# Weighting gathered corners on VectorE in five unlinked pieces instead of two linked halves

### What does this kernel compute?

```python
off = conv2d(x, w_off, b_off, stride=1, pad=1)
off = off.reshape(n, 2, K * K, h, w).mean(axis=2)
...
warped = grid_sample_bilinear(x, gx, gy)
return conv2d(warped, w_conv, b_conv, stride=STRIDE, pad=K // 2)
...
# grid_sample_bilinear ends with
return corner(y0, x0, wy0 * wx0) + corner(y0, x1, wy0 * wx1) + corner(y1, x0, wy1 * wx0) + corner(y1, x1, wy1 * wx1)
...
x = x + _L0_conv_ref(_gn(x), L0_conv_w_off, L0_conv_b_off, L0_conv_w_conv, L0_conv_b_conv)
x = x + _L1_conv_ref(_gn(x), L1_conv_gamma, L1_conv_beta, L1_conv_w1, L1_conv_b1, L1_conv_w2, L1_conv_b2)
```

### Which lines change?

`weighted` takes one tile of 128 pixels (both images, 512 numbers in a partition) instead of half a band (1,280 numbers). It is called five times, and only the last call is linked. The five pieces read and write parts of `gat` that don't overlap.

```diff
-            def weighted(n, half):
-
-                u, b = n % 2, n % BANDS
-                if half == 0:
+            def weighted(n, t):
+
+                u, at = n % 2, n % BANDS * TILES
+                if t == 0:
                     v.wait_ge(gat_in[u], 16 * 2 * TILES * (n // 2 + 1))
-                g = gat[:, u].rearrange("p t i (k c) -> p (t i k) c", c=C)[:, 4 * TILES * half:4 * TILES * (half + 1)]
-                at = b * 2 * TILES + TILES * half
-                wb = wgt[:, at:at + TILES, :].rearrange("p t k -> p (t k)").unsqueeze(2).broadcast_to([P, 4 * TILES, C])
+                g = gat[:, u, t].rearrange("p i (k c) -> p (i k) c", c=C)
+                wb = wgt[:, 2 * (at + t):2 * (at + t + 1), :].rearrange("p t k -> p (t k)").unsqueeze(2).broadcast_to([P, 8, C])
                 return nc.vector.tensor_tensor(g, g, wb, ALU.mult)
...
                 if n is not None:
-                    link(weighted(n, 0))
-                    link(weighted(n, 1))
+                    for t in range(TILES):
+                        ins = weighted(n, t)
+                    link(ins)
```

### What did one profiled run look like?

One profiled execution on the slowest core, in us unless ns is written; L12 is line 12 of the kernel. 1 busy time (PEld: TensorE's weight loads), 2 busy tenths in 40 slices (PEclk: granted clock), 3 DMA queues, 4 the chain that ended last, 5 costly groups with the idle time before them and its releaser, 6 DMA issues. The chain is left out here.

```text
span 1246.6 us, 16973 instructions
## 1 busy us (share of the span) xinstructions
PE 745.0 (60%) x5663; PEld 431.3 (35%) x5663; DVE 741.8 (60%) x1702; ACT 430.4 (35%) x714; POOL 439.8 (35%) x417
## 2 busy tenths in 40 slices
PE   0621467577678778687756457774843866535514
PEld 0421344344345444344433243342423421131103
DVE  4242646665568967667776449785954655634353
ACT  0410312132225545345533304443431455414310
POOL 4005346567657447346543306675510000000000
PEclk9965578687768879788877658887775876756655
DMA  4582654344835444434533102333210001000100
GB/s 150 140 220 77 204 134 121 97 118 108 254 101 142 125 110 112 126 102 128 129 107 93 55 2 91 90 107 94 78 43 1 20 28 40 35 1 25 40 2 2
DMA packets 177610, 113.82 MB, mean 91 GB/s; under 512 B 156676, under 2 KB 157060, under 8 KB 177524
## 3 DMA queue, kind: packets, MB, share of 16 engines
q1 hardware_dynamic: 153716, 60.02, 18.1%
q0 software_dynamic: 19200, 52.45, 14.7%
q10 hardware_dynamic: 4608, 0.26, 0.2%
HBM read 67.42 MB, written 40.73 MB: 87 GB/s over the span
## 5 line engine op out<-in xcount | busy, mean ns | idle before, releaser
L499 POOL DMA_INDIRECT gat<-table,idx_i x400 | 426.1, 1065 | 467.4 <-DVE wsplit L848 281.9
L1324 PE MATMUL ps<-wring,conv_lhs 128*64 128x320 f16 (+1 forms) x2880 | 292.7, 346 | 60.3 <-issue 58.4
L1324 PEld LDWEIGHTS ps<-wring,conv_lhs 128*64 128x64 f16 x2880 | 189.0, 125 | 170.3 <-issue 124.7
L591 ACT ACTIVATE hid<-ps,b_gain 128x320 f32<-128x320 f32 x160 | 75.1, 520 | 210.4 <-issue 193.8
L1356 PE MATMUL ps<-d_band,cst 128*32 128x320 f32 x160 | 78.5, 582 | 76.1 <-ACT d_band L575 29.0
L832 DVE TENSOR_TENSOR gat<-gat,wgt 128x1280 f32<-128x1280 f32 x80 | 119.2, 1489 | 7.8 <-issue 4.6
L546 ACT ACTIVATE wsplit<-gat 128x640 f16<-128x640 f32 x40 | 29.4, 735 | 211.0 <-DVE gat L840 172.0
L1337 PE MATMUL ps<-xb,w_gain 64*128 64x320 f32 x320 | 90.3, 600 | 12.1 <-ACT hid L591 6.2
L782 DVE TENSOR_TENSOR zband<-ps,zband 64x640 f16<-64x640 f32 x40 | 33.2, 830 | 73.0 <-ACT zband L538 66.3
L1346 PE MATMUL ps<-hid,w_lhs 128*64 128x320 f32 x320 | 73.5, 544 | 2.0 <-DVE pos L792 1.4
L943 DVE TENSOR_TENSOR e_band<-ps,e_band 128x320 f32<-128x320 f32 x80 | 39.0, 488 | 53.7 <-PE ps L1346 48.1
(11 more groups left out here) (253 smaller groups left out, 1156.0 us busy)
## 6 DMA issues: line engine op xcount, KB each, us to landing
table<-tok SPq DMA_DIRECT2D x160, 160.0 KB
xb<-x SPq DMA_DIRECT2D x16, 800.0 KB, 6.6
y<-e_band SPq DMA_DIRECT2D x40, 320.0 KB
gat<-table,idx_i POOLq DMA_INDIRECT x400
xb<-zband SPq DMA_DIRECT2D x60, 35.0 KB
zmoved<-zband SPq DMA_DIRECT2D x60, 35.0 KB
sums<-m_band SPq DMA_DIRECT2D x120, 5.0 KB
wrep<-sums SPq DMA_DIRECT2D x12, 50.0 KB
```

The costliest lines, as they stand in the source:

```text
L499: pool.indirect_dma_start(gat[:, u, t, im, :], None, tables[q][:, :], bass.IndirectOffsetOnAxis(ap=idx_i[:, b * TILES + t, im:im + 1], axi ...
L591: ins = nc.scalar.activation(hid[:, k, im, :], ps[:, TWO + im, 0:CPX], ACT.Relu, bias=b1_gain[:, q % 2, im:im + 1])
L1324: ins = nc.tensor.matmul(ps[im * C:(im + 1) * C, CONV + k, lo * W:hi * W], conv_lhs[:, a, t, :], wring[:, im, first - 1 + dy + lo:first - ...
```

### How long did it take before?

| | |
|---|---|
| time, median of 3 runs | 1236.15 us (1230.01 to 1247.53) |
| profiled execution | 1248.47 us, its span 1246.6 us |
| VectorE busy | 741.8 us (60%) |
| TensorE matmuls busy | 745.0 us (60%) |
| ScalarE busy | 430.4 us (35%) |
| GpSimd busy | 439.8 us (35%) |
| L832, the product, 80 instructions | 119.2 us, 1489 ns each |
| L836, L840, L848 beside it | 59.7 us for L836; the other two about 0.82 us in each band |

### Faster or slower?

The edit cost 3.8% of the run time.

The kernel after takes 1287.9 us (median of 10 runs) against 1242.18 us for the kernel before in its 10 runs: a ratio of 1.0379, 95% interval 1.033 to 1.0429. It is slower by 46 us. Ratios are taken over the fast runs of both kernels alone, so they differ a little from the quotient of the medians.

What follows compares the result with a forecast made beforehand. The prediction took VectorE as busy for most of each slot, with waits for TensorE's offsets hiding the extra 0.13 us in 23 slots. The other 17 add 2 us, GpSimd nothing: 1238 us, 8 times in 10 between 1224 and 1253.

Steps and rivals of the forecast that it cites:

- The length of the product: VectorE's product, opening its slot: five pieces take 4 x 0.61 + 0.69 = 3.13 us, against 3.00 for two linked halves.
- unlinked pieces overlap: In VectorE's product, unlinked instructions overlap a little: 512 elements take about 0.61 us start to start, the last piece 0.69.
- the way to a slower kernel that the prediction named: Product pieces not overlapping: 3.45 us, 0.45 more in 40 slots, 18 us, 1254 us; slower by over 2% got 0.04.
- The sum of 2 us for what VectorE adds to the path: In the 17 slots where positions do not wait, the product's extra 0.13 us may reach the end: 2 us.
- So I count nothing: GpSimd's gather calls beside the product (1.63 us against 0.94) might ease, but GpSimd then waits anyway: counted as nothing.
- the 0.13 us would disappear in the wait for the positions: After the product, VectorE's positions wait for TensorE's offsets; in those 23 slots the extra 0.13 us is hidden.
- The count of 23 waiting slots: VectorE waits before the positions 23 times over the run, 99 us in all, leaving 17 of 40 slots exposed.
- The slots, told as 15.5 to 19 us: In the middle of the kernel each slot, one band of one image pair, takes about 15.5 to 19 us.
- The range of 1224 to 1253 us: Whole kernel: 8 times in 10 between these times, around 1238 us; earlier times before spread from 1230 to 1248.

### Why was the prediction wrong?

The main cause, outright: beside the short pieces GpSimd's gather calls are held up for long far less often, the ten calls of a band then mostly follow each other without a break, and TensorE's convolution is held up when it falls into such a row. The numbers: calls of over 1.5 us fell from 28 of 400 to 9; the convolution's busy time and issue idle (idle time in which it waited for nothing that the profile shows) grew from 351.1 to 387.0 us, 35.9 us beside the 41.5 by which the span grew; and six of the 39 slots made 40.1 us of the loss. In each of the six a gather call of 1.89 to 2.28 us was gone, and one convolution took 7.97 to 13.99 us in place of 2.63 to 4.38.

That gathers are needed for the loss is shown: with all of them left out of both kernels, pieces (1054.76 us) and halves (1052.2 us) were 2.6 us apart. That the spacing of the calls matters is shown too: with the pieces kept and three rests of GpSimd put into each band's row, the kernel took 0.944 of the time of the kernel before, where without the rests it took 1.038 in an earlier comparison. The rests also gained 16 us ahead of the first product, where the pieces play no part, and the kernel before was not tried with them. So the step from the lost long calls to the 46 us rests on the six slots, and not on a run that changed these calls alone.

Point by point:

- **The length of the product** was forecast as 3.13 us in place of 3.00. It measured 3.12 us in the median (3.08 to 3.25) in place of 3.01. This was right, and so was the claim that unlinked pieces overlap; the way to a slower kernel that the prediction named (no overlap, 3.45 us, 1254 us) did not happen. With all five pieces linked, a product half a microsecond longer still, the kernel took 1289.82 us, no different from after.
- **The sum of 2 us for what VectorE adds to the path** was right as far as it went: pieces and halves without gathers were 2.6 us apart.
- **"So I count nothing"** for GpSimd is the step that failed. The prediction saw a gather call of 1.63 us beside the product against 0.94 elsewhere, saw that shorter pieces might ease it, and put its worth at zero because GpSimd had slack. The calls did get shorter (1065 to 1028 ns on the mean). But what counted was not when GpSimd ended, but what its calls did to TensorE. The 37 ns saved in each call stand for the lost breaks in the row. A sign stood in the profile before: 58.4 us of issue idle in a run of matmuls that wait for nothing.
- **That the 0.13 us would disappear in the wait for the positions** took TensorE's part of the slot as fixed. The wait grew by 31 us (99.6 to 131.0) as TensorE's convolutions grew. The count of 23 waiting slots was off as well: in the trace before, 3 of the 23 waits (21 of the 99 us) stand ahead of the first product and 19 (75 us) right behind a product. The term built on it is so small that this changes nothing. The slots, told as 15.5 to 19 us, run from 9.8 to 27.8 us, two of about 60 aside.
- **The range of 1224 to 1253 us** was built from VectorE's terms and the spread of the runs, with nothing for a reaction of another engine.

That the size and not the links is at work: halves with the first link taken out took 1246.93 us (calls of 1074 ns, 29 of them over 1.5 us), pieces with every link kept 1289.82 us (1014 ns, 7 of them). That it isn't the mere shift: the halves with a delay of about 0.1 us behind them took 1250.83 us (1064 ns, 31 over 1.5 us). Such shifts do move single slots: with the link taken out the slots of bands 5 and 10 grew by 8.0 and 5.9 us, and there too the 2 us call was gone, but other slots gave as much back. The two times near 1290 go with 9 and 7 long calls, the three from 1242 to 1251 with 28 to 31.

The Trainium skill, page "SBUF — State Buffer", section "SBUF: two separate sides", says that VectorE and GpSimd share a pair of ports as an exclusive lock, held for the whole instruction, and that a VectorE operation with two SBUF inputs takes part in it against a GpSimd operation that reads SBUF. The trace agrees in kind: a call beside the product of 1,280 elements took up to 2.28 us against 0.95 alone, and beside linked pieces of 512 at most 1.47. By the same section TensorE's ports wait for nobody. No run here shows by what way gathers hold up a convolution whose matmuls wait for nothing, nor whether GpSimd's calls or the transfers that they start do it; it is shown only that with the gathers the gaps come and without them they don't.

The lower clock is a part of the lump, not its start: in band 30 the first gap came while the granted clock was 1.00, and the stretch at the 1.2 GHz level followed it.

### What carries over to other kernels?

When an instruction is cut up or merged, look at what the engine beside it does during it, and not only at whether that engine has slack: a long instruction may be what spaces another engine's calls. Where GpSimd issues many indirect gathers in a row and TensorE shows idle time on issue inside a run of matmuls that wait for nothing, try small rests between the calls: here 1.65 us of rest in a band of about 20 us took some 9% off the kernel with the pieces (0.944 over 1.038, from two comparisons with the kernel before).

### What did the runs show of the hardware that was not expected?

- TensorE's issue depends on whether gathers are on. In the five traces with gathers and no rests (halves, halves with one link, halves with a delay behind, pieces, pieces all linked) 102 of 400 convolutions ran with no gather call on, and none of these had gaps that sum to over 0.5 us. Of the 73 that began when four or more unbroken calls had started (none over 1.3 us, no idle time over 0.6 us between them) 62 had such gaps; of the other 225, 52. The number of convolutions with such gaps hardly differs (20 to 23 in the halves, 24 in the pieces); their gaps are longer in the pieces (78 to 80 us in all, against 57 to 60). Without gathers the convolution's idle time is 0.0.
- The 36 matmuls of a convolution take 2.66 us undisturbed (5.01 us at a granted clock of 0.50, without gathers) and up to 16.3 us in such a row (226.1 to 242.4 us in the trace before). The trace has no instruction fetch in that stretch.
- Unlinked instructions of VectorE, one behind the other, kept GpSimd out for longer than one of them lasts: beside the unlinked pieces the longest gather call was 3.88 us, beside the same pieces linked 1.47 us, and beside the halves 3.68 us with the first unlinked and 2.28 us with both linked. Such calls were few, and the times of linked and unlinked pieces were the same.
